# A graph layer with sorted edges: record slots summed inside the edge loop, from four chunks of tiles

**Profiler page.** The page is one execution under the profiler, slowest core; times in us unless marked ns, Lnnn a source line. Parts: engine busy times, 40 slices in busy tenths (PEclk is TensorE's granted clock), DMA queues, the critical chain, the costliest instruction groups (busy, mean ns, idle before and its releaser), DMA issues. The chain is left out here.

```text
span 9077.6 us, 130129 instructions
## 1 busy us (share of the span) xinstructions
PE 4762.8 (52%) x24671; PEld 4306.6 (47%) x24674; DVE 3182.9 (35%) x15343; ACT 1797.6 (20%) x6599; POOL 5202.1 (57%) x5767
## 2 busy tenths in 40 slices
PE   3555555555555555555555557899921333323335
PEld 3445445454444444444544446799821333223335
DVE  4333333333333333333333334566621222222224
ACT  1222222222222222222222223344300000000000
POOL 3555555555555555555555554566646666666663
PEclk8665656556666665565666666555565555555555
DMA  4010000000000000000000000233210000000000
GB/s 120 20 22 19 19 19 19 19 19 19 19 19 19 19 19 19 19 19 18 19 19 19 19 19 18 53 73 73 61 16 10 11 11 11 11 11 11 11 11 13
DMA packets 464957, 219.63 MB, mean 24 GB/s; under 512 B 361567, under 2 KB 439358, under 8 KB 463959
## 3 DMA queue, kind: packets, MB, share of 16 engines
q0 software_dynamic: 153824, 119.45, 6.8%
q1 hardware_dynamic: 310310, 80.63, 4.4%
q10 hardware_dynamic: 624, 17.76, 0.6%
HBM read 157.35 MB, written 79.67 MB: 26 GB/s over the span
## 5 line engine op out<-in xcount | busy, mean ns | idle before, releaser
L604 POOL DMA_INDIRECT records<-rec,pos x1664 | 1655.1, 995 | 1993.1 <-DVE pos L1272 1347.6
L658 POOL DMA_INDIRECT ring<-h_rows,didx x1568 | 1500.0, 957 | 900.8 <-issue 553.7
L931 PE MATMUL bank<-wdst,ring 96*128 96x128 f32 x3328 | 1090.9, 431 | 1443.8 <-ACT ring L728 1436.7
L594 POOL DMA_INDIRECT ring<-h_rows,sidx x1568 | 1521.0, 970 | 533.3 <-issue 476.0
L931 PEld LDWEIGHTS bank<-wdst,ring 96*128 96x128 f32 x3328 | 881.6, 324 | 1481.3 <-issue 1481.3
L1266 DVE TENSOR_TENSOR prod<-bank,q_row 128x392 f32<-128x392 f32 x416 | 235.8, 567 | 2921.4 <-remote 2823.4
L1257 DVE TENSOR_TENSOR acc<-acc,bank 128x65 f32 x3328 | 739.7, 222 | 960.2 <-remote 345.6
L932 PE MATMUL bank<-wsrc,cmb 113*128 113x128 f32 x3328 | 1037.9, 415 | 0.0
L1257 DVE TENSOR_TENSOR xs<-xs,bank 128x32 f32 x1664 | 305.3, 183 | 1725.4 <-remote 1270.3
L932 PEld LDWEIGHTS bank<-wsrc,cmb 113*128 113x128 f32 x3328 | 893.9, 328 | 0.0
L1063 PE MATMUL bank<-ring,ohd 128*128 x1664 | 384.3, 402 | 919.0 <-DVE ohd L1412 575.3
(11 more groups left out here) (216 smaller groups left out, 8011.7 us busy)
## 6 DMA issues: line engine op xcount, KB each, us to landing
ring<-records SPq DMA_DIRECT2D x104, 536.0 KB, 4.2
cmb<-by_d_ea SPq DMA_DIRECT2D x1664, 8.0 KB
records<-rec,pos POOLq DMA_INDIRECT x1664
ring<-h_rows,sidx POOLq DMA_INDIRECT x1568
ring<-h_rows,didx POOLq DMA_INDIRECT x1568
by_d_ea<-in_ea ACTq DMA_DIRECT2D x8, 1579.0 KB, 18.3
h_rows<-h SPq DMA_DIRECT2D x1, 2496.0 KB, 16.2
h_rows<-ring SPq DMA_DIRECT2D x1, 1664.0 KB, 13.1
```

The source lines that it names most:

```text
L594: nc.gpsimd.indirect_dma_start(out=hring[:, m * W + r * U + u, :], out_offset=None, in_=h3_rows, in_offset=bass.IndirectOffsetOnAxis(ap=si ...
L604: nc.gpsimd.indirect_dma_start(out=records, out_offset=bass.IndirectOffsetOnAxis(ap=pos[:, r, u:u + 1].bitcast(U32), axis=0), in_=rec[:, r ...
L658: nc.gpsimd.indirect_dma_start(out=h2g[:, w * W + t, :], out_offset=None, in_=h2_rows, in_offset=bass.IndirectOffsetOnAxis(ap=didx[:, k, t ...
L931: nc.tensor.matmul(p, cmb_dst[:, r % 2, u, :], wdst[:, :], start=True, stop=False)
```

**Old kernel.**

- time, median of 3 runs: 9089.37 us (9078.87 to 9098.58)
- profiled execution: its own time: 9079.25 us
- profiled execution: span: 9077.6 us
- PE busy: 4762.8 us (52%)
- weight loads busy: 4306.6 us (47%)
- DVE busy: 3182.9 us (35%)
- ACT busy: 1797.6 us (20%)
- GpSimd busy: 5202.1 us (57%)
- first to last scatter of records: 150.6 to 5767.7 us
- first to last matmul that sums records: 5781.9 to 6565.7 us
- first to last gather of the last stage: 6657.9 to 8962.1 us
- first to last matmul of the last stage: 6684.8 to 9062.7 us

**Task.**

```python
h = jnp.maximum(_layernorm(x, axis=-1), 0.0)
# GNN layer 0, edges = [src, dst], past = src, future = dst
x_p, x_f = h[past], h[future]
flow_fwd = jnp.concatenate([x_f, x_p, edge_attr], axis=1)
flow_bwd = jnp.concatenate([x_p, x_f, edge_attr], axis=1)
flow = _mlp(jnp.concatenate([flow_fwd, flow_bwd]), Wf1, bf1, Wf2, bf2)
flow_total = jax.ops.segment_sum(flow, jnp.concatenate([future, past]), num_segments=12500)
x = x + _mlp(flow_total, Wn1, bn1, Wn2, bn2)
# layer 1: each node sums the features of the other end of its edges
h = jnp.maximum(_layernorm(x, axis=-1), 0.0)
x = x + jax.ops.segment_sum(h[dst], src, num_segments=12500)
```

**Modification.** The 1563 tiles of edges are split into four chunks of 520, 408, 344 and 291 tiles. The records of a chunk go to a region of their own, sorted by `src` within it; the counts and the schedule are made for each chunk (four offset rows, added by one more matmul in each sub-round). A finished chunk's records can be summed while later edges are worked: from round 42 on, each of the 62 rounds left also sums one window of 24 record slots, in groups of four, with 2, 1, 2 and 1 groups behind its four sub-rounds. There are 84 windows, 2016 slots; 22 windows are left for after the loop. The one-hots of the records are all made by DVE (GpSimd made half of them), straight from the loaded records, and the last stage works through the same 2016 slots. ACT copies the record columns that this stage needs by window, GpSimd's gathers take their indices from there, and its loop is unrolled. The source schedule is made after the first round and no longer ahead of it. The core of the diff:

```diff
+SG = 6
+SWIN = SG * U
+PLAN = (2, 1, 2, 1)
+CHUNKS = (520, 408, 344, -(-E // P) - 1272)
+K = len(CHUNKS)
+FIRST = tuple(sum(CHUNKS[:c]) for c in range(K))
+CW = tuple(-(-(n + NB - 1) // SWIN) for n in CHUNKS)
+CS = tuple(sum(CW[:c]) * SWIN for c in range(K))
+NS = sum(CW)
+J2 = NS * SWIN
+REC_AT = tuple(FIRST[c] + c * SWIN for c in range(K))
+RT = REC_AT[-1] + CHUNKS[-1] + SWIN
+SR = 2
+DS0 = 2 * U
+I0 = 42
...
+            def load_records(s, first=False):
+                at = nc.values_load_multi_w_load_instructions(
+                    window[0:1, bass.ds(s, 1)], engines=[sp.engine], min_val=0, max_val=RT - SWIN,
+                    skip_runtime_bounds_check_because="the schedule clamps it to this range")[1][0]
+                if not first:
+                    sp.wait_ge(ssum_ready, SG * (s - SR + 1))
+                    sp.sem_inc(sp_tick, 1)
+                    sp.wait_ge(kept, s - SR + 2)
+                    sp.sem_inc(sp_tick, 1)
+                if not first or s > 0:
+                    sp.wait_ge(ld_srec, 16 * s)
+                    sp.sem_inc(sp_tick, 1)
+                at_s = s % SR * SWIN
+                sp.dma_start(srec[:, bass.ds(at_s, SWIN), :], records[bass.ds(at * P, SWIN * P), :].rearrange("(t p) c -> p t c", p=P)).then_inc(ld_srec, 16)
+            def scattered(i):
+                for r in range(R):
+                    sp.wait_ge(sct[r], 16 * U * (i - 3))
+                    sp.sem_inc(sp_tick, 1)
+            sp.wait_ge(src_sched_done, 1)
+            sp.wait_ge(tail_written, 16 * (K + 1))
+            for s in range(SR):
+                scattered(I0 + s)
+                load_records(s, True)
...
+            with sp.Fori(I0 + SR, NI) as i:
+                scattered(i)
+                load_records(i - I0)
+                load_edges(i, 0, False)
             for r in range(R):
                 sp.wait_ge(sct[r], 16 * U * NI)
-            sp.wait_ge(tail_written, 32)
...
+            with sp.Fori(NI - I0, NS) as s:
+                load_records(s)
...
+            for w in range(TW):
+                if w >= RING:
+                    pool.wait_ge(nsum_ready, slots_done(w - RING))
+                for t in range(w * W, w * W + W):
+                    nc.gpsimd.indirect_dma_start(
+                        out=h2g[:, t % (RING * W), :], out_offset=None, in_=h2_rows,
+                        in_offset=bass.IndirectOffsetOnAxis(ap=dst_tiles[:, t:t + 1].bitcast(U32), axis=0)).then_inc(gh[w % SW], 16)
+                if w > 0:
+                    pool.wait_ge(gh[(w - 1) % SW], 16 * W * ((w - 1) // SW + 1))
+                    pool.sem_inc(gathered, 1)
...
+            def keep_columns(s):
+                act.wait_ge(ld_srec, 16 * (s + 1))
+                act.sem_inc(act_tick, 1)
+                at = act.value_load(keep_at[0:1, bass.ds(s, 1)], min_val=0, max_val=NT)
+                act.wait_ge(kept, s + 1)
+                act.sem_inc(act_tick, 1)
+                tiles = srec[:, bass.ds(s % SR * SWIN, SWIN), :]
+                nc.scalar.copy(src_tiles[:, bass.ds(at, SWIN)], tiles[:, :, HID + 1])
+                nc.scalar.copy(dst_tiles[:, bass.ds(at, SWIN)], tiles[:, :, HID + 2]).then_inc(kept, 1)
+            def edges(i, first, last, sources, s=None):
                 for r in range(R):
                     hidden(i, r, first)
+                    if s is not None and r == 2:
...
+                nc.tensor.matmul(q[:, 0:U, :].rearrange("p u b -> p (u b)"), ones_h[0:3, :], off_rows[:, bass.ds(at, U * NB)], start=False, stop=False)
...
+            def sum_records(s, m):
+                n = s * SG + m
+                at = four(pe, slot_row, n * U, SR * SWIN - 1)
+                pe.wait_ge(soh_ready, n + 1)
+                pe.sem_inc(pe_tick, 1)
+                for u in range(U):
+                    ins = nc.tensor.matmul(e_bank[m % 2][:, u * ACC:(u + 1) * ACC], e_oh[m % 2][:, u, :],
+                                           srec[:, bass.ds(at[u], 1), 0:ACC].rearrange("p a c -> p (a c)"), start=True, stop=True)
+                ins.then_inc(ssum_ready, 1)
+            def edges(i, first, last, gathered=True, next_gathered=True, s=None):
...
+                    if s is not None:
+                        for m in range(sum(PLAN[:r]), sum(PLAN[:r + 1])):
+                            sum_records(s, m)
             pe.wait_ge(ones_set, 1)
-            pe.wait_ge(sched_read, 2 * (J // JC))
-            pe.wait_ge(base_copied, 2 * (J // JC))
-            pe.wait_ge(sched_done, 2)
+            pe.wait_ge(sched_read, J // JC)
+            pe.wait_ge(base_copied, J // JC)
+            pe.wait_ge(sched_done, 1)
+            pe.wait_ge(off_ready, 1)
             transposes(0, 0)
             transpose_sources(0, 0, True)
             pe.wait_ge(lo_ready, 1)
             expand(0, 0, True)
             edges(0, True, False)
-            with pe.Fori(1, NTW - 1) as i:
+            source_schedule()
+            pe.wait_ge(qsel_ready, 1)
+            with pe.Fori(1, I0) as i:
                 edges(i, False, False)
-            edges(NTW - 1, False, False, True, False)
+            with pe.Fori(I0, NTW - 1) as i:
+                edges(i, False, False, s=i - I0)
+            edges(NTW - 1, False, False, True, False, s=NTW - 1 - I0)
             with pe.Fori(NTW, NI - 1) as i:
-                edges(i, False, False, False, False)
-            edges(NI - 1, False, True, False, False)
...
+                edges(i, False, False, False, False, s=i - I0)
+            edges(NI - 1, False, True, False, False, s=NI - 1 - I0)
+            with pe.Fori(NI - I0, NS) as s:
+                for m in range(SG):
+                    sum_records(s, m)
+            pe.wait_ge(dve_s, DS0 + NS * SG * U)
...
+            def record_one_hot(s, m, at, u):
+                col = bass.ds((s * SG + m) * U + u, 1)
+                ins = nc.vector.tensor_scalar(e_oh[m % 2][:, u, :], iota128[:, :], base_row[0][:, col], srec[:, bass.ds(at[u], 1), HID + 1], ALU.add, ALU.is_equal)
+                if u == U - 1:
+                    ins.then_inc(soh_ready, 1)
+            def sum_step(s, m, adds=True, ahead=True, behind=None):
+                n = s * SG + m
+                s1, m1 = (s, m + 1) if m < SG - 1 else (s + 1, 0)
+                at1 = four(dve, slot_row, (s1 * SG + m1) * U, SR * SWIN - 1) if ahead else None
+                if ahead and m1 == 0:
+                    dve.wait_ge(ld_srec, 16 * (s1 + 1))
+                    dve.sem_inc(dve_tick, 1)
+                if adds:
+                    at = four(dve, blk[0], (n - 1) * U, NB)
+                    if behind is not None:
+                        dve.wait_ge(acc_done, behind)
+                        dve.sem_inc(dve_tick, 1)
+                    dve.wait_ge(ssum_ready, n)
+                    dve.sem_inc(dve_tick, 1)
+                for u in range(U):
+                    if adds:
+                        dve.wait_ge(dve_s, DS0 + (n - 1) * U + u)
+                        ins = add_step(acc, at, e_bank[(m - 1) % 2], ACC, u)
+                        ins.then_inc(dve_s, 1)
+                    if ahead:
+                        record_one_hot(s1, m1, at1, u)
...
+                    add_and_prepare(i, r, first, ahead, None if s is None or start and r == 0 else (s * SG + m0 - 1) * U)
+                    if s is not None:
+                        for m in range(m0, m0 + PLAN[r]):
+                            sum_step(s, m, adds=not (start and m == 0), behind=i * R + r + 1 if m == m0 else None)
...
+            edges(0, True, False)
+            source_schedule()
+            with dve.Fori(1, I0) as i:
+                edges(i, False, False)
+            dve.sem_inc(dve_s, DS0)
+            dve.wait_ge(ld_srec, 16)
+            at0 = four(dve, slot_row, 0, SR * SWIN - 1)
+            for u in range(U):
+                record_one_hot(0, 0, at0, u)
+            edges(I0, False, False, 0, True)
+            with dve.Fori(I0 + 1, NI - 1) as i:
+                edges(i, False, False, i - I0)
+            edges(NI - 1, False, True, NI - 1 - I0)
+            with dve.Fori(NI - I0, NS - 1) as s:
+                for m in range(SG):
+                    sum_step(s, m)
+            for m in range(SG):
+                sum_step(NS - 1, m, ahead=m < SG - 1)
+            at0 = four(dve, blk[0], (NS * SG - 1) * U, NB)
+            dve.wait_ge(ssum_ready, NS * SG)
+            for u in range(U):
+                dve.wait_ge(dve_s, DS0 + (NS * SG - 1) * U + u)
+                add_step(acc, at0, e_bank[(SG - 1) % 2], ACC, u).then_inc(dve_s, 1)
+            dve.wait_ge(dve_s, DS0 + NS * SG * U)
+            dve.wait_ge(kept, NS + 1)
...
+            def neighbour_one_hot(n, r, at, u):
+                ins = nc.vector.tensor_scalar(s_oh[r][:, u, :], iota128[:, :], base_row[0][:, bass.ds(n * U + u, 1)], src_tiles[:, bass.ds(at[u], 1)],
+                                              ALU.add, ALU.is_equal)
                 if u == U - 1:
```

(89 more changed lines are left out.)

547 lines of the change are left out of this document (244 added, 303 removed).

**Forecast.** The prediction took the serial path through GpSimd to bound the edge loop, PE to fill the record stage and GpSimd's gathers to end the last stage: 9089 - 335 + 217 + 30 - 100 = 8900 us, between 8620 and 9230 us.

**Outcome.** New time over old: 1.0834, so slower.

The kernel takes 9838.77 us (median of 8 runs, 9834.13 to 9859.72) where the kernel before took 9083.71 us (8 runs beside it). The ratio is 1.0834, with a 95% interval of 1.0822 to 1.0845: 755 us slower. The profiled execution took 9839.51 us, with a span of 9837.9 us.

| stretch | before | after | difference |
|---|---|---|---|
| start to the first scatter of round 42 | 2480 | 2538 | +58 |
| rounds 42 to 103, to the last scatter | 3288 | 4001 | +713 |
| record sums behind the loop | 798 | 471 | -327 |
| node stage, to the first gather of the last stage | 92 | 92 | 0 |
| last stage, to the end | 2420 | 2736 | +316 |

A forecast was written before the change was run, and what follows sets the result against it.

The forecast's parts named there:

- the record sums left behind the loop: Stage after the loop: 22 windows, 132 groups at 3.4 us of DVE, 450 us; a gain of 335 us.
- The making of the schedule: Source schedule setup on one partition, before the later rounds: grows by 30 us.
- six groups are 20 us of DVE in a round: Edge loop: the groups fit into 28 us of DVE idle time, adding 3.5 us a round, 217 us over 62 rounds.
- two groups delaying the positions and the scatters on every pass: Edge loop, slower case: 9 us more a round, 560 us, makes 9245 us; slower by over 0.2% at 0.24.
- GpSimd's 1568 gathers set the end: Last stage: 2016 slots stay just under the gathers' rate; dropping copied indices and their waits gives back 100 us.
- The lower clock that the prediction counted in: Edge loop: a busier PE lowers the clock, included in the 3.5 us added to a round.

**Why the prediction was wrong.**

The prediction was 8900 us, with a range up to 9230; measured were 9839 us. One term held: the record sums left behind the loop (335 us less foreseen, 327 measured; estimated 3.4 us for a group of four slots on DVE, and 471 us / 132 groups = 3.6). The making of the schedule, 30 us foreseen, shows as 35 us up to round 1; the whole stretch up to round 42 grew by 58. Two terms failed, by 496 and by 416 us.

**The main cause of the measured outcome is that the record sums lengthen the edge loop by 713 us, where 217 us were foreseen.** The step that failed was: six groups are 20 us of DVE in a round, DVE stands idle for 28 us in it, so nearly all fits in, and 3.5 us are added. With the windows loaded in the loop but not summed, a round took 53.9 us, as before the change (53.8); with the sums it took 65.0 us. So loads, copies and the extra counting matmul cost under 1 us, and the sums cost 11.1 us a round. Three differences were measured:

- 5.3 us for DVE's one-hots and additions, with TensorE's record matmuls left out (59.2 us a round).
- 2.4 us for TensorE's record matmuls and their address loads, with DVE's share left out (56.3 us).
- 3.2 us for TensorE standing in its own order behind the one-hots of the second group of a sub-round; that much came back when this group was issued one sub-round later (61.8 us).

They come to 10.9 of 11.1 us, but such parts need not add up: in rounds 98 to 102, where GpSimd has no gathers left to issue, the same three come to 26.4 us where the whole is 21.4. The granted clock differed too, between 0.54 and 0.65.

The idle time was no slack. The round is a cycle: GpSimd issues scatters and gathers, then waits for the positions of the next four tiles, and these need TensorE's counts, which need what TensorE does before them. DVE's idle time was mostly the wait inside this cycle. Without gathers a sub-round of the kernel before took 8.8 us, against 13.9 with them, and the difference is what four gathers take (4 x 1.29 us). So at most 5.1 us of a sub-round, 20 us of a round, could be filled, and not 28. Without gathers the six groups lengthened a round from 35.2 to 56.4 us, 3.5 us for each, as estimated; the sub-rounds with two groups took 16.9 and 18.2 us, over 13.9, those with one 9.2 and 12.1, under it. With gathers, the two-group sub-rounds took 17.9 and 17.5 us, and hold 8.2 of the 10.4 us that a round with gathers gained.

That bound is not the whole account. With DVE's share alone, and with the second group issued later, no sub-round without gathers took over 13.0 us, so all should have fitted in beside the gathers; yet with gathers a round took 4.7 and 7.5 us more than without sums (60.3 and 63.1 against 55.6). The traces show what comes in: steps of DVE's own instruction stream (register and semaphore steps) that take over 600 ns. From round 42 to 96 there are 0.05 of them in a round of the kernel before and 0.04 with windows loaded but not summed, 8.5 in the kernel after (6.1 us a round), 11.2 with DVE's share alone and 9.7 with the second group issued later; every one lies within a run of GpSimd's transfers or less than 3 us behind it, and in rounds 98 to 103 there is none in the kernel after. That they make up the rest was not tried: the loop was not run with shorter runs of transfers, nor with the six groups spread evenly, and so this part of the cause stays open. GpSimd's idle time in front of the scatters shows the growth from the other side: 1993 us before, 2780 after.

The prediction named two groups delaying the positions and the scatters on every pass as its strongest way to the other side, with 9 us a round in place of 3.5, and 9245 us in all; 11.3 us was measured. The way was about right and a fifth too small, its chance was too low, and one reason for it, the order in which TensorE takes the groups, was missed.

**The last stage became 316 us longer, where 100 us less were foreseen.** The failed step was: GpSimd's 1568 gathers set the end, and 2016 slots stay just under their rate. The slots did not stay under it. While GpSimd issues gathers, the sums went at 0.62 slots per us before the change and after it. 1664 slots nearly fitted beside the gathers at that pace; 2016 do not. The rest was worked off in four stalls of GpSimd with the ring of gathered tiles full, three of them at the borders between chunks (322 us against 54), and behind the last gather (188 us against 101). That pace is not DVE's own: with one address load fewer in each group it stayed at 0.64 and only the stalls and the end grew shorter, by 165 us in all; with a pause of GpSimd after every eight gathers it rose to 0.84, the stalls were gone, and the stage took 2352 us in place of 2720.

The lower clock that the prediction counted in did not come: the granted clock from round 42 on was 0.65 against 0.62.

**What to carry to other kernels.**

Idle time of an engine inside a cycle of several engines is not slack. An upper bound of the slack is seen where the part of another engine that sets the pace is absent (here 5.1 us of a sub-round, from the rounds without gathers), and it is to be compared with the largest single piece of added work, not with the mean. It is a bound only: here work that was within it still cost 4.7 and 7.5 us a round, once it ran beside GpSimd's transfers. Where an engine takes its work in order, a group whose operand another engine has yet to make should be issued behind work that is ready. When work is moved so that it is split into more pieces (2016 slots for 1664), every later stage that walks the pieces pays as well, at the pace that it has beside its neighbours and not at the pace that it has alone.

**What the runs showed of the hardware.**

A long run of GpSimd's indirect transfers holds the other engines back. The timeline of the last stage of the kernel after, near the end of a run of 16 gathers:

```profile
7805.41 1.91 PE L1087 MATMUL bank<-ring,ohd 128*128 x8 [3.22 <-DVE ohd L1507]
...
7811.99 0.95 POOL L682 DMA_INDIRECT ring<-h_rows,ring  x1 [0.30 <-issue]
7813.17 0.19 DVE L1344 TENSOR_TENSOR xs<-xs,bank 128x32 f32 x1 [8.10 <-issue]
...
7816.37 0.94 POOL L682 DMA_INDIRECT ring<-h_rows,ring  x1 [3.43 <-remote]
...
7817.70 0.63 PE L1087 MATMUL bank<-ring,ohd 128*128 x2 [10.38 <-DVE ohd L1507]
```

DVE's next addition came only at 7813.17, after 8.10 us without tensor work, when the run ended (7811.99 + 0.95), and TensorE then waited 10.38 us for the next one-hots. DVE's register steps and address loads in the same 50 us (durations ns: min/median/max):

```profile
L359 DVEq FUSED_REGOPS  x16: 4/76/701, 7800.3 to 7848.0; - x16
L359 DVEq TENSOR_LOAD <-sched x9: 559/564/700, 7799.7 to 7847.3; - x9
```

A register step takes 76 ns in the median and up to 701 ns in such a stretch: from 7806.81 to 7813.81 DVE began six steps (register steps, loads and a wait), each of about 700 ns and 1400 ns behind the one before. Over the whole stage, of DVE's register and semaphore steps in a run of 16 gathers, 15 of 2337 in its first 8 us took over 600 ns, and 363 of 385 from 12 us on; more than 3 us behind a run it was none of 1614. (In the one run of 197 gathers at the start DVE had none over 600 ns, but made only the additions of 40 slots in 246 us, against 152 with pauses.) The loop shows a delay too: in one sub-round of the kernel after the last count matmul is recorded at 4011.02, but the DVE operation that waits for it starts at 4018.17, 1.8 us after the end of the last gather of GpSimd's run (4015.39 + 0.95). In the kernel before, the same operation starts 1.6 us behind the end of GpSimd's run of transfers in the median. That it is the run that matters, and not the number of gathers, is shown by the pause after every eight: the same 1568 gathers, and 0.84 slots per us in place of 0.62. The Trainium skill, page "Trainium Architecture — The Big Picture", section "What this means for kernel authors", says that the engines are independent processors, and that among their ways to SBUF only the port pair shared by DVE and GpSimd contends. This case does not agree with that as a full account of independence: the register steps of DVE move no tensor, and they became up to nine times as long. By what path the engines are held back no run here shows.

A set of four slot addresses is one load of 559 to 564 ns on DVE in front of the group, two of them 1.27 us with their register steps, against 0.22 us for each addition of the group. The Trainium skill, page "DMA: Bandwidth & Descriptors", section "Latency and other measured facts", gives a floor of about 600 ns for such a load. On DVE the trace comes within 41 ns of it, from below; on TensorE the same kind of load took 333 ns in the median, so it is no floor here. With the loads, a group of four slots in the record stage takes 3.5 us, of which DVE is busy for 2.3; its groups of additions there, between 6565 and 7000 us:

```profile
L1344 DVE TENSOR_TENSOR acc<-acc,bank 128x65 f32 x496 | 108.2, 218 | 185.8 <-issue 185.8
```

124 groups in 435 us, and 185.8 us of idle time in front of the additions, 1.5 us for each group.
